# A routing table built with its one-hot operands exchanged, and half of one operand made by GpSimd

## The diff under test

The operands of the table's matmuls are exchanged: the one-hots of the tile are the weights and those of the row are streamed, so the result is `[n_tiles, 128]`. VectorE makes the tile one-hots of two of the four picks of a group, GpSimd those of the other two; TensorE waits for both. At the end VectorE copies the result out of PSUM, TensorE transposes it into the second half of `logits`, and VectorE goes on from there.

```diff
@@ -703,6 +703,8 @@
     NE = NT * experts
     PICKS_G = 4
     GROUPS = picks * NT // PICKS_G
+    POOL_J = 2
+    s_slots, s_oh_pool, s_codes = sem("slots"), sem("onehots_by_pool"), sem("codes_by_tile")
     s_oh, s_map, s_saved = sem("onehots"), sem("rows_mapped"), sem("tokens_saved")
     with ExitStack() as ctx:
         def sb(name, shape, dt=F32):
@@ -721,6 +723,7 @@
         tile_of, row_of = sb("tile_of", [T, 2, NT]), sb("row_of", [T, 2, NT])
         shifted = sb("shifted", [T, 2, NT], I32)
         oh_row, oh_tile = sb("oh_row", [T, 2, PICKS_G, P]), sb("oh_tile", [T, 2, PICKS_G, n_tiles])
+        by_tile = sb("by_tile", [n_tiles, P])
         code, second = sb("code", [P, n_tiles]), sb("second", [P, n_tiles])
         turned = ctx.enter_context(nc.psum_tensor(f"turned_r{layer}", [KC, 2, 2, 512], F32))
         logits = ctx.enter_context(nc.psum_tensor(f"logits_r{layer}", [P, 2, 512], F32))
@@ -762,10 +765,25 @@
 
             for g in range(GROUPS):
                 pe.wait_ge(s_oh, g + 1)
+                pe.wait_ge(s_oh_pool, g + 1)
                 for j in range(PICKS_G):
-                    ins = pe.matmul(logits[:, 0, 0:n_tiles], oh_row[:, g % 2, j], oh_tile[:, g % 2, j],
+                    ins = pe.matmul(logits[0:n_tiles, 0, 0:P], oh_tile[:, g % 2, j], oh_row[:, g % 2, j],
                                     start=g == 0 and j == 0, stop=g == GROUPS - 1 and j == PICKS_G - 1)
                 ins.then_inc(s_map, 1)
+            pe.wait_ge(s_codes, 1)
+            pe.transpose(logits[:, 1, 0:n_tiles], by_tile[:], chip.ident[0:n_tiles, 0:n_tiles]).then_inc(s_codes, 1)
+
+        @block.gpsimd
+        def _(pool):
+            pool.wait_ge(s_slots, 1)
+            for g in range(GROUPS):
+                n, t = divmod(g * PICKS_G, NT)
+                if g >= 2:
+                    pool.wait_ge(s_map, g - 1)
+                for j in range(PICKS_G - POOL_J, PICKS_G):
+                    ins = pool.tensor_scalar(oh_tile[:, g % 2, j], chip.iota[0:T, 0:n_tiles], tile_of[:, n, t + j:t + j + 1],
+                                             chip.codes[:, n, t + j:t + j + 1], ALU.is_equal, ALU.mult)
+                ins.then_inc(s_oh_pool, 1)
 
         @block.sync
         def _(sp):
@@ -885,7 +903,8 @@
             step(dve.tensor_copy(shifted[use], slot[use]))
             step(dve.tensor_scalar(shifted[use], shifted[use], LOG_P, None, ALU.arith_shift_right))
             step(dve.tensor_copy(tile_of[use], shifted[use]))
-            step(dve.scalar_tensor_tensor(out=row_of[use], in0=tile_of[use], scalar=float(-P), in1=slot[use], op0=ALU.mult, op1=ALU.add))
+            dve.scalar_tensor_tensor(out=row_of[use], in0=tile_of[use], scalar=float(-P), in1=slot[use], op0=ALU.mult, op1=ALU.add).then_inc(s_slots, 1)
+            dve.wait_ge(s_slots, 1)
             for g in range(GROUPS):
                 n, t = divmod(g * PICKS_G, NT)
                 if g >= 2:
@@ -893,12 +912,14 @@
                 shape = [T, PICKS_G, P]
                 dve.tensor_tensor(oh_row[:, g % 2], row_of[:, n, t:t + PICKS_G].unsqueeze(2).broadcast_to(shape),
                                   chip.iota[0:T].unsqueeze(1).broadcast_to(shape), ALU.is_equal)
-                for j in range(PICKS_G):
+                for j in range(PICKS_G - POOL_J):
                     ins = dve.tensor_scalar(oh_tile[:, g % 2, j], chip.iota[0:T, 0:n_tiles], tile_of[:, n, t + j:t + j + 1],
                                             chip.codes[:, n, t + j:t + j + 1], ALU.is_equal, ALU.mult)
                 ins.then_inc(s_oh, 1)
             dve.wait_ge(s_map, GROUPS)
-            step(dve.tensor_copy(code[:], logits[:, 0, 0:n_tiles]))
+            dve.tensor_copy(by_tile[:], logits[0:n_tiles, 0, 0:P]).then_inc(s_codes, 1)
+            dve.wait_ge(s_codes, 2)
+            step(dve.tensor_copy(code[:], logits[:, 1, 0:n_tiles]))
             dve.tensor_copy(chip.dst[:, 0:n_tiles], code[:])
             step(dve.tensor_scalar(second[:], code[:], float(B * HW), float(-B * HW), ALU.is_gt, ALU.mult))
             step(dve.tensor_tensor(code[:], code[:], second[:], ALU.add))
```

## What the kernel has to compute

```python
logits = jnp.einsum('btc,ce->bte', x, Wg)          # 8 experts
probs = jax.nn.softmax(logits, axis=-1)
top_vals, top_idx = jax.lax.top_k(probs, TOP_K)    # 2 picks; layer 0 has 1
gates = (jax.nn.one_hot(top_idx, E, dtype=probs.dtype) * top_vals[..., None]).sum(-2)
h = jax.nn.relu(jnp.einsum('btc,ech->bteh', x, W1) + b1)
y = jnp.einsum('bteh,ehc->btec', h, W2) + b2
out = jnp.einsum('bte,btec->btc', gates, y)
```

## The kernel as it stood

| | before |
|---|---|
| time, median of 3 runs | 2697.14 us |
| profiled execution, its own time | 2712.36 us |
| its span | 2710.4 us |
| mean granted TensorE clock | 0.879 |
| PE busy | 2291.5 us (85%) |
| DVE busy | 1197.0 us (44%) |
| POOL busy | 394.0 us (15%) |

### Profiler output for the unedited kernel

How to read it: one execution, slowest core, us unless ns; L and a number is a source line. 1 busy time by engine, 2 the same in 40 slices (tenths; PEclk the granted TensorE clock), 3 DMA queues, 4 the chain that set the end, 5 groups by cost and what they waited for, 6 DMA issues and landing times. The chain is left out here.

```text
span 2710.4 us, 56113 instructions
## 1 busy us (share of the span) xinstructions
PE 2291.5 (85%) x21128; PEld 1914.4 (71%) x21129; DVE 1197.0 (44%) x2642; ACT 966.7 (36%) x1610; POOL 394.0 (15%) x315
## 2 busy tenths in 40 slices
PE   5999997799395997999996799991999997789992
PEld 2667766698274995767765799980576766689992
DVE  4655553422453343655654522226465553622223
ACT  1444452243010442444442154430355453133330
POOL 2000000233000002000000134332000000033441
PEclk9799996799695998799995599995699998599996
DMA  3000005111102100000006111112000002411113
GB/s 89 4 8 8 8 8 167 41 39 34 49 0 72 45 14 13 2 8 8 14 2 188 49 39 39 39 35 71 13 8 8 8 9 54 135 34 39 39 39 119
DMA packets 55332, 108.39 MB, mean 40 GB/s; under 512 B 10386, under 2 KB 46440, under 8 KB 53888
## 3 DMA queue, kind: packets, MB, share of 16 engines
q1 hardware_dynamic: 40356, 75.32, 10.1%
q0 software_dynamic: 13920, 28.34, 3.3%
q10 hardware_dynamic: 896, 2.41, 0.3%
HBM read 72.17 MB, written 23.79 MB: 35 GB/s over the span
## 5 line engine op out<-in xcount | busy, mean ns | idle before, releaser
L1087 PE MATMUL pH_f<-xT_f,own_f 96*128 96x128 f32 (+3 forms) x4224 | 514.2, 279 | 2.0 <-DVE xT_f L1156 2.0
L1087 PEld LDWEIGHTS pH_f<-xT_f,own_f 96*128 96x128 f32 (+1 forms) x4224 | 498.9, 195 | 3.6 <-DVE xT_f L1156 3.6
L1096 PE MATMUL pY_f<-w,hT_f 128*128 (+1 forms) x2112 | 374.7, 327 | 3.0 <-DVE y_f L1167 3.0
L489 ACT ACTIVATE pt_a<-E_a 98x784 f32<-98x784 f32 x288 | 237.1, 823 | 381.1 <-PE E_a L653 381.0
L522 DVE TENSOR_REDUCE nm_a<-S_a 98x4 f32<-98x784 f32 x288 | 280.5, 974 | 194.4 <-PE S_a L641 188.9
L1096 PEld LDWEIGHTS pY_f<-w,hT_f 128*128 128x128 f32 (+1 forms) x2112 | 339.2, 186 | 4.5 <-issue 4.2
L1134 ACT ACTIVATE hT_f<-pH_f 128x384 f32<-128x384 f32 (+1 forms) x352 | 167.8, 477 | 469.5 <-PE pH_f L1087 469.5
L641 PE MATMUL S_a<-ka_a,qa_a 64*98 64x196 f32 x2304 | 275.4, 360 | 28.8 <-DVE qa_a L420 15.9
L641 PEld LDWEIGHTS S_a<-ka_a,qa_a 64*98 64x98 f32 x2304 | 176.7, 169 | 106.0 <-issue 66.8
L653 PE MATMUL E_a<-qa_a,ka_a 64*98 64x196 f32 x2304 | 242.7, 329 | 2.1 <-ACT pt_a L489 2.1
L1167 DVE TENSOR_TENSOR y_f<-pY_f,b 128x192 f32<-128x192 f32 (+1 forms) x176 | 63.0, 358 | 395.7 <-PE pY_f L1096 395.7
(11 more groups left out here) (180 smaller groups left out, 2657.5 us busy)
## 6 DMA issues: line engine op xcount, KB each, us to landing
w<-in_L_w_dram SPq DMA_DIRECT2D x6, 4608.0 KB
rows_c<-expert_rows_out SPq DMA_DIRECT2D x40, 294.0 KB
ka_a<-kT_a SPq DMA_DIRECT2D x72, 98.0 KB, 2.9
expert_rows_in<-xn SPq DMA_DIRECT2D x3, 2352.0 KB
rel<-in_L_rel_dram SPq DMA_DIRECT2D x3, 1792.0 KB
w<-in_L_w_dram SPq DMA_DIRECT2D x2, 1728.0 KB
res<-in_x_dram SPq DMA_DIRECT2D x4, 588.0 KB
x_f<-xn SPq DMA_DIRECT2D x32, 73.5 KB
```

What stands on the lines that cost most here:

```text
L489: act.activation(pt[:, u % 4], E[:, :, 0:DUO], ACT.Exp).then_inc(s_exp, 1)
L1087: ins = pe.matmul(pH[:, k % 2, g, j * rows:(j + 1) * rows], own[0:kk, k % 2, kt, f:f + P], xT[0:kk, k % 2, kt], start=kt == 0, stop=kt == 1)
L1096: ins = pe.matmul(pY[:, 0:C], hT[:, k % 2, j], w2[:, bass.ds(e * (KF * C) + j * C, C)], start=j == 0, stop=j == KF - 1)
```

## On the chip

New time over old: 1.0042, so close to no change.

The changed kernel is slower: 2710.17 us against 2697.54 us, medians of 7 runs each; the ratio is 1.0042, with a 95% interval of 1.0023 to 1.0061. Two later comparisons on other occasions gave 1.0051 (1.0031 to 1.0070) and 1.0021 (1.0005 to 1.0037). The profiled execution took 2714.5 us, its span is 2712.7 us.

A forecast was written before the change was run, and what follows sets the result against it. TensorE was taken to limit the table's loop. 31 groups save 9 to 15 us, the turn adds 3 to 4, earlier first groups save 1: net 7 to 12 less, of 2697.1, giving 2687 us, range 2675 to 2701.

The forecast's parts named there:

- the rise of the clock: In the table's loop, TensorE's clock goes from 0.50 to 1.00 after some 4 us; eight passes then take 1.0 us.
- The turn back: At each layer's end, a PSUM copy of 0.25 us and a transpose of about 0.7 us; 3 to 4 us in all.
- GpSimd's pair: In each group of the loop, GpSimd's two one-hots of 56 columns take 0.6 to 1.0 us, a guess.
- 1.3 to 1.5 us expected: Time of a loop group with two buffers and hand-offs; 31 groups gain 0.3 to 0.5 us from 1.81.
- The prediction's strongest rival: In the loop, clock stays 0.50 or GpSimd's pair exceeds 1.8 us a group: 2704 us; slower was given 0.12.
- The first groups come 0.3 us earlier: At the start of each layer's loop, the first groups come 0.3 us sooner, 1 us in all.
- as was said for the low clock: In the loop at the low clock, exchanging operands gains nothing: a pass stays at about 230 ns.
- The reason given: In the loop before the change, 128 weight columns set the pass and the 56 streamed hide behind them.

## Review

### Why the prediction was wrong

The prediction was 2687 us, 7 to 12 us faster. Measured was 2710.17 us against 2697.54 us (1.0042, with 1.0023 to 1.0061 as the interval), slower, and outside the range of 2675 to 2701 us.

**The main cause.** GpSimd's two one-hots of each group, 1.64 us for the pair, set the pace of the table's loop at 1.91 us a group instead of 1.81, and the turn of the result came on top; the rise of the clock that was to pay for both did not come. With GpSimd's half alone (operands as before, nothing turned back) the routing blocks of the three layers were 5.0 us longer than before; with the exchange alone (VectorE making all one-hots) the loop kept its 1.81 us a group. The turn back adds 0.68 to 0.73 us a layer, 2.1 us. Together that is the 7.1 us by which the routing blocks of layers 0, 2 and 3 grew (72.73 to 74.20, 91.98 to 94.81, 91.90 to 94.74 us).

**The step that failed: the clock rises to 1.00 after some 4 us of the new stage, and eight passes then take 1.0 us.** The prediction took it from the experts' matmuls, which run at 1.00 and stream 128 columns. In the loop the granted clock was 0.50 in the 15 us window of layer 3, and passes stayed 213 ns apart. The reading was half right. Sixty-four matmuls of the exchanged form that wait for nothing, appended to the loop of the kernel before, went to 1.00 after some 5 us and took 16.5 us for 128 passes; the same number in the form of before stayed at 0.50 for 27.5 us. But in the loop TensorE takes over a new group every eight passes. Even with VectorE making all one-hots, the sixteen passes of two groups, 213 ns apart, fill 3.41 of 3.62 us; the profile counts TensorE busy throughout, as the latency of one matmul covers the gap, and only the weight loads show it (waits of 0.16 and 0.37 us for the one-hots). At that pace the clock stayed at 0.50 in layer 3, and with weights padded to 128 columns too. It did rise now and then. Over all traces, the operands stand as before in 18 passages of the loop, and the clock rose in none of them; they are exchanged in 15, and it rose in 3, at their ends: for the last 3 us in layer 0 with the exchange alone, for the last 3 us in layer 2 with the padded weights, and for the last 6 us of layer 0 in a third trace of the changed kernel, whose block was 1.26 us shorter than in the first. (In a fourth the rise falls on the last 0.1 us of the loop.) So why it stays low in most loops is not shown. The added matmuls had neither the hand-overs nor VectorE at work on one-hots beside them; which of the two mattered was not separated. The Trainium skill, in "TensorE: Matmul & The Clock Gate", section "A second HAM failure mode: psum-queue depth-cycling", describes a kernel whose TensorE idles briefly and often between groups of matmuls, so that its clock goes back and forth. The traces here agree in part: the clock rose for the last 3 to 6 us in 3 of the 15 loops with exchanged operands, and stayed low in the others.

**The size that failed: GpSimd's pair takes 0.6 to 1.0 us.** It took 1.64 us. (The prediction did add "more when it contends with VectorE", but put no time on it.) In the timeline its first operation of a group takes 1.15 us and its second 0.55 us. The first starts 0.06 us after VectorE's and ends just after VectorE is done with its own 1.1 us; the second runs while VectorE is idle. The start of the loop in layer 3 of the changed kernel rules out that the first is slow for being first or for coming after a wait. There GpSimd makes four in a row, while VectorE works from 2340.01 to 2342.19 without a pause; the four rows are each from a view of their own:

```profile
2340.08 1.14 POOL L784 TENSOR_SCALAR oh_tile_r<-iota,tile_of_r,codes 98x56 f32<-98x56 f32 x1 [53.33 <-DVE row_of_r L906]
...
2341.19 1.07 POOL L784 TENSOR_SCALAR oh_tile_r<-iota,tile_of_r,codes 98x56 f32<-98x56 f32 x1
...
2342.20 0.55 POOL L784 TENSOR_SCALAR oh_tile_r<-iota,tile_of_r,codes 98x56 f32<-98x56 f32 x1
...
2342.73 0.55 POOL L784 TENSOR_SCALAR oh_tile_r<-iota,tile_of_r,codes 98x56 f32<-98x56 f32 x1
```

The two beside VectorE are slow, the second of a pair too, and the two after it are fast. So the same operation on 98x56 costs twice as much beside VectorE. The Trainium skill, in "GPSIMD Engine Reference", section "8. Key points", states that GpSimd shares its interfaces to SBUF with VectorE, with contention when VectorE runs a two-port mode or reads two inputs from SBUF; VectorE's row one-hots, the 0.69 us operation beside the slow one, read two. The prediction took its rate from a copy of 3136 columns (0.9 ns a column), where the fixed cost of an instruction does not show, and added too little for it: even undisturbed, 56 columns take 0.55 us.

**What follows for the group: 1.3 to 1.5 us expected, 1.91 us measured.** GpSimd works 3.35 us on two groups and waits 0.47 us for the buffers, 3.81 us together. A risen clock would not have brought the forecast either: where it was at 1.00 in the third trace, in layer 0, TensorE waited 1.18 and 0.82 us for GpSimd, and three groups took 1.65 us each. The prediction's strongest rival named this way out ("the clock stays at 0.50 or GpSimd's pair takes over 1.8 us a group") and gave 2704 us for it. The clock did stay low; the pair itself stayed under 1.8, but with its wait for the buffers it is over, since the kernel has only two.

**The first groups come 0.3 us earlier: wrong.** The prediction counted VectorE's shorter work there and not GpSimd's. GpSimd takes 3.2 us for its first two groups, and the third group starts 4.36 us after the first instead of 3.61 us.

**What held.** Passes with 56 weight columns and 128 streamed cost what those with 128 and 56 cost (320 passes, 72.5 against 72.2 us), as was said for the low clock. The reason given, that 128 weight columns set the pass and the 56 streamed hide behind them, is half of it: with 56 weight columns the 128 streamed ones set the same 213 ns. The ends of both kernels' routing set the time of the routing block: the blocks repeat to 0.02 us in the kernel before, and grow by what the parts grow. The turn back was rightly put on the path; its size was 2.1 us and not 3 to 4. (The prediction's own parts, 0.25 and 0.7 us a layer, add up to 2.9.)

**What stays open.** The medians differ by 12.6 us, the routing by 7.1. A delay of 7.2 us in the same places cost 3.5 us by the ratio (1.0013, 1.0001 to 1.0025), so a later routing showed no cost beyond its own 7.2 us; that would leave the changed kernel something else to lose. But its three comparisons gave 1.0042, 1.0051 and 1.0021, and the middle of the last is 5.7 us. The attention of layer 0, ahead of all that was changed, took 396.5 and 405.1 us in two traces of the kernel before and 398.2 to 406.3 us in three of the changed one, and was longer where the clock first rose later (42.8 and 59.0 us; 48.2 and 57.8 us). Whether the changed program meets the late rise more often than others was not settled: it did in 2 of 3 traces, the kernel before in 1 of 2, and the six other edited kernels, with one trace each, in none (41.5 to 49.2 us).

### What to carry to other kernels

Before work is given to another engine, look at which engine waits in the loop: here VectorE already waited for TensorE, 0.34 us in every two groups, and the two one-hots that were moved to GpSimd came back as 1.64 us where VectorE takes 0.52 us for two. An engine is costed by the smallest instruction it has to issue, with its neighbour at work, not by its rate on a long row. And a clock seen at 1.00 in one stage is not promised to another with the same pass: see whether TensorE is handed work in small groups (here that went with a low clock in most loops, though it was not shown to be the cause), and read the gaps from the weight loads, since the matmuls' busy time hides short ones.

### What the runs showed of the hardware

- The granted clock stayed at 0.50 through 27.5 us of matmuls without a wait, with 128 weight columns and 56 streamed; with 56 and 128 it went to 1.00 after some 5 us, one-hot or dense alike. The first stretch is shown as busy as the second.
- A pass of 128 streamed columns is 213 ns at 0.50 and 109 ns at 1.00, from the start of one to the next in the added matmuls of layer 2.
- GpSimd's one-hot on 98x56 takes 0.55 us alone and 1.07 to 1.15 us beside VectorE.
- Stages ahead of every edit differ from one execution to the next: the attention of layer 0 took 396.5 and 405.1 us in two traces of the same kernel, and 394 to 406 us over eleven traces of eight kernels, so that changes of 0.2% in this program are better read from blocks between fixed marks than from the whole.
